# A masked attention one block ahead: where the pad mask is made, and what VectorE hands to POOL and ScalarE

**Profile.** How to read it: one execution, slowest core, us unless ns; L and a number is a source line. 1 busy time by engine, 2 the same in 40 slices (tenths; PEclk the granted TensorE clock), 3 DMA queues, 4 the chain that set the end, 5 groups by cost and what they waited for, 6 DMA issues and landing times. The chain is left out here.

```text
span 1588.3 us, 29051 instructions
## 1 busy us (share of the span) xinstructions
PE 1393.3 (88%) x9586; PEld 1125.8 (71%) x9587; DVE 698.4 (44%) x2242; ACT 653.1 (41%) x1466; POOL 486.8 (31%) x551
## 2 busy tenths in 40 slices
PE   4999978999999999799997899948588898686598
PEld 3666756699999996577776799945456777555587
DVE  4666725300000006277743300046654564459575
ACT  3354533244444442246662344433343444323352
POOL 4456531022222211213411022225237534031330
PEclk9899998999999999879998999978699999888799
DMA  8500006366666643000005465620137873010000
GB/s 280 163 2 1 2 1 218 117 197 201 198 203 195 205 152 119 7 14 15 15 8 150 163 212 189 209 66 1 36 133 228 285 222 113 1 53 1 1 26 26
DMA packets 114126, 175.84 MB, mean 111 GB/s; under 512 B 20555, under 2 KB 90845, under 8 KB 113513
## 3 DMA queue, kind: packets, MB, share of 16 engines
q1 hardware_dynamic: 103855, 146.35, 29.3%
q0 software_dynamic: 10176, 28.24, 4.9%
HBM read 135.16 MB, written 39.35 MB: 110 GB/s over the span
## 5 line engine op out<-in xcount | busy, mean ns | idle before, releaser
L1442 ACT ACTIVATE kT<-ps,b_sb 128x128 f32<-128x128 f32 x312 | 114.8, 368 | 155.6 <-PE ps L1557 134.7
L718 ACT ACTIVATE wbuf<-ps 128x512 f32<-128x512 f32 (+1 forms) x256 | 123.6, 542 | 85.6 <-PE ps L963 85.2
L1557 PEld LDWEIGHTS ps<-qT,wbuf 128*128 128x128 f32 x1248 | 145.4, 192 | 3.9 <-issue 1.9
L1557 PE MATMUL ps<-qT,wbuf 128*128 128x128 f32 x1248 | 145.7, 275 | 1.7 <-issue 1.7
L1567 PE MATMUL ps<-L0f_second,kT 128*128 x624 | 141.1, 379 | 0.0
L277 POOL TENSOR_TENSOR sm<-sm,mhalf 128x4 f32<-128x4 f32 (+1 forms) x40 | 45.0, 1124 | 292.2 <-DVE sm L272 292.2
L1567 PEld LDWEIGHTS ps<-L0f_second,kT 128*128 128x128 f32 x624 | 115.5, 190 | 14.1
L963 PE MATMUL ps<-nmT_r,sel_r 32*128 32x256 f32 (+1 forms) x512 | 110.9, 429 | 0.0
L765 DVE CUSTOM_DVE_ANT_0 ps<-ps,ts 128x128 f32<-128x128 f32 (+1 forms) x256 | 83.1, 391 | 44.3 <-PE ps L939 44.2
L768 DVE TENSOR_REDUCE nmax<-ps 128x2 f32<-128x512 f32 x128 | 80.5, 684 | 32.8 <-PE ps L939 32.7
L1968 ACT ACTIVATE kT<-ps,b_sb 128x128 f32<-128x128 f32 x152 | 55.6, 368 | 72.8 <-PE ps L2055 62.8
(11 more groups left out here) (455 smaller groups left out, 3146.0 us busy)
## 6 DMA issues: line engine op xcount, KB each, us to landing
wbuf<-in_L_w SPq DMA_DIRECT2D x66, 1024.0 KB, 5.1
tree_rows<-rt SPq DMA_DIRECT2D x3, 3151.0 KB, 23.2
prob<-tree_rows SPq DMA_DIRECT2D x69, 137.0 KB, 3.7
tree_outputs<-probT SPq DMA_DIRECT2D x69, 128.0 KB
L0f_second<-in_L_w SPq DMA_DIRECT2D x8, 1024.0 KB, 11.5
ts<-in_L_b SPq DMA_DIRECT2D x58, 128.0 KB, 3.0
wbuf<-in_L_rec SPq DMA_DIRECT2D x3, 2048.0 KB, 9.3
expert_rows<-vbuf SPq DMA_DIRECT2D x2, 2048.0 KB, 12.3
```

The source lines that it names most:

```text
L718: act.activation(PT[:, k, :, q0:], ps[:, a_bank("ST", b, k), :].rearrange("p (h s) -> p h s", h=2)[:, :, q0:], ACT.Exp, scale=scale).then_ ...
L1442: act.activation(hs[:, f, :], hidden(f), func, bias=b1_sb[:, v, f:f + 1]).then_inc(h_in, 1)
L1557: ins = pe.matmul(hidden(f), first[v][:, kk, f * P:(f + 1) * P], xgT[:, kk, :], start=(kk == 0), stop=(kk == KD - 1))
```

**Old kernel.**

| | us |
|---|---|
| median of 3 runs (1587.04 to 1593.61) | 1590.52 |
| profiled execution | 1590.82 |
| its span, first to last instruction | 1588.3 |
| ring of the trees | 1201 to 1320 |
| trees' attention | 1320 to 1385 |
| padded attention | 1390 to 1482 |
| last phase | 1483 to 1588 |

**Task.**

```python
# third feed-forward: three hard decision trees give q, k, v
q, k, v = _fff(x, *q_tree), _fff(x, *k_tree), _fff(x, *v_tree)
attn = softmax(einsum('bqd,bkd->bqk', q, k) / sqrt(256))
out  = einsum('bqk,bkd->bqd', attn, v)
# fourth cross attention, Q = layernorm(x), K = V = ctx
q, k, v = Q @ Wq + bq, K @ Wk + bk, V @ Wv + bv
scores = einsum('bqd,bkd->bqk', q, k) * scale
scores = where(pad_mask == 0, -1e9, scores)
out = layernorm(softmax(scores) @ v @ Wo + bo, g0, beta0)
```

**Change tried.**

1. *Scores one block ahead*, in both attentions: TensorE does scores(b+1) ahead of turn(b), VectorE the maxima or the mask of b+1 ahead of the outputs of b. `rowsum` gets a column for even and one for odd blocks.
2. *The multiplying mask goes to the keys.* SP loads the pad vector a second time, into `hbuf`, behind the ring's first eight row loads. VectorE makes `padm` after the outputs of the ring's sixth step. POOL multiplies it into `ctxT` (the finished keys), one instruction of 2x512 per block, behind its last scatter and ahead of its first gather. Padded keys are then 0 and so are their scores.
3. *The additive mask* `pada` is made by VectorE at the end of the trees' phase.
4. *The mask in the padded phase* is one fused instruction for each 128 queries: add `pada` to the PSUM scores, scale by -1, keep the minimum, which is the negated maximum. It leaves the negated scores; the exponentials take `scale=-1.0`.
5. *Moved off VectorE in the padded phase:* the subtraction L3057 to POOL, behind its two powers of the block; the norm's result to ScalarE (`result_on_act`, ahead of its `norm_T` copies; POOL adds a small product to each power, VectorE a small scalar instruction).

The diff, without the lines that only move a definition:

```diff
@@ phase_trees, vector
+                        done = at_step(0)
+                        outputs(done)
+                        if isinstance(done.g, int) and done.g == ROUND - 1:
+                            dve.wait_ge(ld_keym, 16)
+                            dve.tensor_scalar(padm, padi, 0.0, None, ALU.not_equal).then_inc(keym, 1)
...
                     maxima(0)
                     for blk in range(NB):
+                        if blk + 1 < NB:
+                            maxima(blk + 1)
...
-                        if blk + 1 < NB:
-                            maxima(blk + 1)
...
+                    dve.wait_ge(ld_pad, 16)
+                    dve.tensor_scalar(pada, wbuf[:, 1, T:2 * T].bitcast(I32), 0.0, NEG, ALU.is_equal, ALU.mult).then_inc(pads, 1)
@@ phase_trees, sync
                     for s in range(8):
                         load_rows_of(Step(0, 0, s, 0))
+                    sp.wait_ge(link, T_STEPS)
+                    sp.dma_start(padi, a["pad"].unsqueeze(0).broadcast_to([P, T])).then_inc(ld_keym, 16)
@@ phase_trees, gpsimd
                     for r in range(TREES):
                         pool.wait_ge(sent[r], NT * 16)
+                    pool.wait_ge(keym, 1)
+                    pool.wait_ge(k_in, 2 * NB)
+                    for blk in range(NB):
+                        b = slice(blk * BLK, (blk + 1) * BLK)
+                        pool.tensor_tensor(ctxT[:, :, b], ctxT[:, :, b], padm[:, b].unsqueeze(1).broadcast_to([P, KD, BLK]), ALU.mult).then_inc(keym, 1)
+                    pool.wait_ge(keym, 1 + NB)
@@ phase_trees, tensor
                         if blk + 1 < NB:
                             turn_rows(blk + 1)
+                            scores(blk + 1)
                         turn(blk)
                         pe.wait_ge(got_v[blk], 64)
                         attend(blk)
-                        if blk + 1 < NB:
-                            scores(blk + 1)
@@ phase_padded, gpsimd
                         post.power(pool, blk, 0)
                         nrm.power(pool, blk, 0)
+                        q = slice(blk * 1024, (blk + 1) * 1024)
+                        pool.wait_ge(w_hi, blk + 1)
+                        pool.tensor_tensor(wbuf_r[LAST_LOAD[0]][:, q], wbuf[:, LAST_LOAD[0], q], wbuf_r[1][:, q], ALU.subtract).then_inc(w_lo, 1)
@@ phase_padded, scalar
                     def norm_T(blk):
+                        nrm.result_on_act(act, blk, 0, lambda t: normal(blk, t), lambda t: x_tok[:, blk * 4 + t, :])
@@ phase_padded, vector
-                            dve.tensor_tensor(sc, ps[:, 4 + u, :].rearrange("p (q k) -> p q k", q=2), pm, ALU.mult).then_inc(mskd, 1)
-                            dve.wait_ge(mskd, done + 1)
-                            dve.tensor_tensor(sc, sc, pa, ALU.add).then_inc(mskd, 1)
-                            dve.wait_ge(mskd, done + 2)
-                            dve.tensor_reduce(negmax[:, u, :, 0], sc, AXX, ALU.max, negate=True).then_inc(maxed, 1)
+                            if blk:
+                                dve.wait_ge(e_in, blk * 2 - 1 + u)
+                            for qt in range(2):
+                                ins = dve.tensor_tensor_reduce(out=prob[:, u, qt, 1, :], in0=ps[:, 4 + u, qt * SEQ:(qt + 1) * SEQ],
+                                                               in1=pada[:, blk * BLK + u * SEQ:blk * BLK + (u + 1) * SEQ], scale=-1.0, scalar=BIG,
+                                                               op0=ALU.add, op1=ALU.min, accum_out=negmax[:, u, qt, 0:1])
+                            ins.then_inc(maxed, 1)
...
+                        if blk + 1 < NB:
+                            mask(blk + 1)
                         outputs(blk)
                         post.statistics(dve, blk, 0, tp)
-                        if blk + 1 < NB:
-                            mask(blk + 1)
...
-                        dve.tensor_tensor(wbuf_r[LAST_LOAD[0]][:, q], wbuf[:, LAST_LOAD[0], q], wbuf_r[1][:, q], ALU.subtract).then_inc(w_lo, 1)
-                        nrm.result(dve, blk, 0, lambda t: normal(blk, t), xp)
```

More of the change, by code:

```diff
@@ L2301, in turned @@
                     act.activation(probT[:, u].rearrange("p a b -> p (a b)"), ps[:, 6 + u, :], ACT.Identity).then_inc(self.p_in, 1)
-        vtok = rowsF[:, 4:8, :]
+        pada = attw[:, 0].rearrange("p w k n -> p (w k n)")
         def phase_trees(sync_tail):
@@ L2352, in phase_trees @@
             xs4 = wbuf[:, 0, 0:1024].rearrange("p (t d) -> p t d", t=4)
+            ld_keym, keym, pads = psem(n + "ld_keym"), psem(n + "keym"), psem(n + "pads")
+            padi, padm = hbuf[:, 0:T].bitcast(I32), hbuf[:, T:2 * T]
             s_full, maxed, e_in = (psem(n + x) for x in ("s_full", "maxed", "e_in"))
@@ L2553, in ring_step @@
                             rows_in(s)
-                        outputs(at_step(0))
+                        done = at_step(0)
[3 more added lines that the diff above has]
+                            dve.tensor_scalar(padm, padi, 0.0, None, ALU.not_equal).then_inc(keym, 1)
                     rows_in(Step(0, 0, 0, 0))
@@ L2566, in _ @@
                     for blk in range(NB):
+                        if blk + 1 < NB:
+                            maxima(blk + 1)
                         for u in range(2):
                             dve.wait_ge(e_in, blk * 2 + (u + 1))
-                            dve.reciprocal(rinv[:, u, :, 0], rowsum[:, u, :, 0]).then_inc(rg, 1)
+                            dve.reciprocal(rinv[:, u, :, 0], rowsum[:, u, :, blk % 2]).then_inc(rg, 1)
                             dve.wait_ge(rg, blk * 4 + (2 * u + 1))
@@ L2740, in exponentials @@
                             ins = act.activation(prob[:, u, qt, 0, :], ps[:, 2 + u, qt * SEQ:(qt + 1) * SEQ], ACT.Exp, bias=negmax[:, u, qt, 0:1],
-                                                 accum_out=rowsum[:, u, qt, 0:1])
+                                                 accum_out=rowsum[:, u, qt, blk % 2:blk % 2 + 1])
                         ins.then_inc(e_in, 1)
@@ L2939, in phase_padded @@
             pre = psem(n + "pre")
-            post, nrm = Norm(n + "post", 1, 4), Norm(n + "norm", 1, 4)
+            post, nrm = Norm(n + "post", 1, 4), Norm(n + "norm", 1, 4, 4, on_act=True)
             def normal(blk, t):
@@ L2958, in _ @@
                         nrm.power(pool, blk, 0)
+                        q = slice(blk * 1024, (blk + 1) * 1024)
+                        pool.wait_ge(w_hi, blk + 1)
+                        pool.tensor_tensor(wbuf_r[LAST_LOAD[0]][:, q], wbuf[:, LAST_LOAD[0], q], wbuf_r[1][:, q], ALU.subtract).then_inc(w_lo, 1)
+                    pool.wait_ge(w_lo, 4)
                 @block.scalar
@@ L2969, in exponentials @@
                         for qt in range(2):
-                            ins = act.activation(prob[:, u, qt, 0, :], prob[:, u, qt, 1, :], ACT.Exp, bias=negmax[:, u, qt, 0:1],
-                                                 accum_out=rowsum[:, u, qt, 0:1])
+                            ins = act.activation(prob[:, u, qt, 0, :], prob[:, u, qt, 1, :], ACT.Exp, bias=negmax[:, u, qt, 0:1], scale=-1.0,
+                                                 accum_out=rowsum[:, u, qt, blk % 2:blk % 2 + 1])
                         ins.then_inc(e_in, 1)
@@ L3019, in mask @@
                         for u in range(2):
-                            sc = prob[:, u, :, 1, :]
-                            pm, pa = (x[:, blk * BLK + u * SEQ:blk * BLK + (u + 1) * SEQ].unsqueeze(1).broadcast_to([P, 2, SEQ]) for x in (padm, pada))
-                            done = (blk * 2 + u) * 2
                             dve.wait_ge(s_full, blk * 2 + (u + 1))
-                            dve.tensor_tensor(sc, ps[:, 4 + u, :].rearrange("p (q k) -> p q k", q=2), pm, ALU.mult).then_inc(mskd, 1)
-                            dve.wait_ge(mskd, done + 1)
-                            dve.tensor_tensor(sc, sc, pa, ALU.add).then_inc(mskd, 1)
-                            dve.wait_ge(mskd, done + 2)
-                            dve.tensor_reduce(negmax[:, u, :, 0], sc, AXX, ALU.max, negate=True).then_inc(maxed, 1)
+                            if blk:
[5 more added lines that the diff above has]
+                            ins.then_inc(maxed, 1)
                     def outputs(blk):
@@ L3032, in outputs @@
                             dve.wait_ge(e_in, blk * 2 + (u + 1))
-                            dve.reciprocal(rinv[:, u, :, 0], rowsum[:, u, :, 0]).then_inc(inv, 1)
+                            dve.reciprocal(rinv[:, u, :, 0], rowsum[:, u, :, blk % 2]).then_inc(inv, 1)
                             dve.wait_ge(inv, blk * 2 + (u + 1))
@@ L3053, in _ @@
                         dve.wait_ge(post.link, post.done(blk, 0))
+                        if blk:
+                            dve.wait_ge(nrm.link, nrm.done(blk - 1, 0))
                         nrm.statistics(dve, blk, 0, xp)
-                        q = slice(blk * 1024, (blk + 1) * 1024)
-                        dve.wait_ge(w_hi, blk + 1)
```

(3 more changed lines are left out.)

9 lines of the change are left out of this document (removed).

**Estimate beforehand.** The prediction took VectorE to bound the padded phase and TensorE the ring, with TensorE bounding the padded phase after the change. Padded phase -13.7, trees' attention +2.1 and ring +1.3 took 1590.8 to 1580.5 us, range 1573 to 1588.

**Effect.** Change in run time: -0.8%.

The changed kernel takes 1577.1 us (median of four runs, 1576.2 to 1578.5) against 1589.0 for the kernel before on the same chip: ratio 0.992, 95% interval 0.9904 to 0.9937. Timed again later it gave 0.9922 (0.9907 to 0.9938). It is faster by 12 to 13 us, 0.8%; the forecast said 10.3. The profiled execution took 1576.5 us.

A forecast was written before the change was run, and what follows sets the result against it.

The forecast's parts named there:

- Padded phase, -13.7 forecast: Padded phase: VectorE relief and the new order end it at 1468.5 us, saving 13.7 us.
- the price of POOL's low-halves subtraction in VectorE's tail: Padded phase's end: POOL's subtraction holds up VectorE's small additions, priced at 0.7 us, bounds 0 and 2.3.
- the prediction's window of 16.35 us: Padded phase: the tail after outputs of block 3, 16.35 us with 3.06 us of TensorE work.
- There VectorE bounds: Padded phase before the change: VectorE is busy 16.20 of a block's 17.70 us, the rest waits of its own chain.
- That is under TensorE's, so the bound moves: Padded phase: VectorE's block falls to 11.7 us, so TensorE bounds, at 14 us with a norm, 13 without.
- Trees' attention, +2.1 forecast: Trees' attention: scores wait for ScalarE's key copies, costing 0.7 us in each of three blocks, 2.1 us slower.
- Ring, +1.3 forecast: Ring: the added pad load and VectorE's conversion together cost 1.3 us, bounds -1 and +6.
- the share of the DMA engines for the load: Ring: the pad load takes DMA time from the row loads, 0.5 to 1.5 us.
- The sum: Whole kernel: -13.7 + 2.1 + 1.3 = -10.3 us, giving 1580.5 us.
- The clock took nothing back: Rival, chance 0.23: TensorE's gaps in the padded phase lower its clock, costing 6.7 us, so 1587 us.
- The pad load starved nothing: Rival, chance 0.06: a late pad load holds VectorE's row copies and stops the ring, 1599 us.
- The third rival: Chance 0.16: the attention loses nothing and later gathers clear the third tree's load, saving 1 us more, 1576 us.

The follow-up runs named there:

- experiment 8: Changed kernel with exponentials made a block earlier in both attentions, and in the padded phase the projection ahead of the norm's transposes; ratio 0.9893 to the kernel before.
- Experiment 9: Changed kernel with the padded phase's mask on VectorE as three instructions a half again, at the old lengths; ratio 0.9930 to the kernel before.
- 11: The kernel of experiment 8 with the pad's conversion made by POOL instead of VectorE; median 1573.6 us, ratio 0.9900 to the kernel before.
- Experiment 3: Changed kernel with the padded phase's old order back on TensorE and VectorE, all VectorE relief kept; median 1588.0 us, ratio 0.9987 to the kernel before.
- experiment 10: Changed kernel with the pad loaded twice in the ring and its VectorE conversion made four times in a row; ratio 0.9958 to the kernel before.

**Why the prediction came out as it did.**

The direction was right and so was the mechanism in the main; the size was some 2 us low (ratio 0.992 of 1590.5 is 1577.8; forecast 1580.5, range 1573 to 1588). By the prediction's own steps:

- **Padded phase, -13.7 forecast, -15.4 measured** (97.4 to 82.0). The step that failed is the size of this term. 0.7 of the 1.7 was the price of POOL's low-halves subtraction in VectorE's tail. It hardly arose: POOL's instruction ended at 1454.83 just as VectorE's first small addition began.

```profile
1452.47 2.36 POOL L2972 TENSOR_TENSOR wbuf_r<-wbuf,wbuf_r 128x1024 fp32r<-128x1024 f32 x1
...
1454.81 0.17 DVE L260 TENSOR_TENSOR sm<-stats 128x4 f32<-128x4 f32 x1
```

  That is luck of the timing. In experiments 8, 9 and 11 the addition began 0.2 us before POOL's instruction ended, and took 0.25 or 0.26 us instead of 0.17. The Trainium skill's rule on engines that share SBUF (SBUF — State Buffer, Who interferes with whom), which would have made the hold the full 2.3 us, had next to nothing to act on here. Experiment 9's additions of 1.58 and 1.56 us beside POOL's subtraction agree with it. The other 1.0 is in the blocks: with the phase's start laid on the old one, attends 0, 1 and 2 ended 0.2, 0.4 and 0.6 us, and the outputs 1.0 us, before their forecast. The tail from the end of the outputs was 14.4 us, 14.3 before; the prediction's window of 16.35 us begins 2 us earlier, with these outputs in it.
- **"There VectorE bounds".** Half of it. Experiment 3 took VectorE's work on a block from 16.2 to 11.2 us and the first two blocks stayed at 16: the chain scores, projection, copies, rounding, exponentials, turn was as long. VectorE led in block 2 and at the end. The trace of before had the row that tells it, TensorE's wait of 2.79 us for ScalarE's exponentials in those blocks. That the sum did not suffer is luck: order and relief were costed as one.
- **"That is under TensorE's, so the bound moves".** True for blocks 1 and 2 by 0.5 to 1.5 us. In block 3 VectorE begins its outputs without a wait, and TensorE freed earlier brought only 0.6 us (experiment 8).
- **Trees' attention, +2.1 forecast.** The waits were as forecast (1.23 and 0.34), and the cost is 2.4 us by the means of eleven traces, 2.3 by the stretch from first scores to attend 3 in two.
- **Ring, +1.3 forecast.** No cost could be found: 0 over the first twelve steps, -0.9 over the ring with a scatter of 2 us. The conversion held one weight load by 0.32 us (forecast 0.1 to 1.2); the share of the DMA engines for the load, priced by analogy at 0.5 to 1.5, was not seen in the sum. The load landed in 8.8 us, not in the 4.7 taken from a quieter stretch.
- **The sum.** -15.4 + 2.4 - 0.9 is -13.9. The two profiled spans differ by as much, but that is chance: between them it is -1.2 up to the ring, +0.7 in it, +1.3 in the attention, -15.5 in the padded phase and +0.8 behind it, and the first and last of these come from code that is the same. The medians give 12 to 13, so the phases claim 1 to 2 us more than the totals show; where that goes is open.
- **Rivals.** The clock took nothing back: attends of blocks 0 to 2 ran at 3.69 to 3.72 us in every trace with the new order. The pad load starved nothing, but it had only 2.2 us to spare, and with twice the load and four conversions two steps lost 4.4 us (experiment 10). The third rival came nearest in time (1576), for other reasons than it gave: the attention did lose, and a gain from later gathers is not shown.

**What to carry to other kernels.**

When two engines are close in load, take the work off the busy one and take the waits out of the order in one step: here order alone brought 3.8 us, relief alone 7.9, both together 15.4. Before costing the new bound, lay the chain of each engine from block to block beside the others for every block, the last one above all, since it has fewer terms. And an order moved ahead on one engine asks for the same on the engine that feeds it: with ScalarE's exponentials moved too, the attention's loss of 2.4 us became a gain of 1.6 over the old order.

**What the runs showed of the hardware.**

A VectorE conversion of 128x2048 int32 to float took 1.22 us; on POOL the same size took 5.39. POOL's product of 128x1024 took 2.32 us in place, keys times mask, and 1.87 with the keys as both inputs and another tile as output. A VectorE addition of 128x512 with both inputs in SBUF took 1.58 us instead of 0.69 with such a POOL instruction in progress (experiment 9), while the addition ahead of it, with one input in PSUM, kept its 0.68. An indirect DMA issued by POOL beside VectorE's conversion took 1.85 us instead of 0.96. Waits of 1.2 and 2.2 us in the ring were followed by a clock of 0.57 over 4 us, and the two steps lost 4.4 us, more than the waits. And programs that are the same up to the ring reach it within a range of 5 us, more than most terms of this forecast: the lengths of phases resolve them, the totals don't.
